# A graph layer's maximum: node table in two float32r parts, one group in seven picked by TensorE, four gather buffers

**Trace summary.** How to read it: one execution, slowest core, us unless ns; L and a number is a source line. 1 busy time by engine, 2 the same in 40 slices (tenths; PEclk the granted TensorE clock), 3 DMA queues, 4 the chain that set the end, 5 groups by cost and what they waited for, 6 DMA issues and landing times.

```text
span 3638.4 us, 79374 instructions
## 1 busy us (share of the span) xinstructions
PE 3140.1 (86%) x22288; PEld 2261.8 (62%) x22288; DVE 2231.0 (61%) x6415; ACT 1318.6 (36%) x3403; POOL 2524.1 (69%) x2661
## 2 busy tenths in 40 slices
PE   3399999999489999975999999999999999999983
PEld 1188888888488989875455555555555555555543
DVE  5688888886400000028677777777777777777767
ACT  5366666665200000004333333333333333333330
POOL 4566666665477777773777777777777777777765
PEclk9999999999699999987999999999999999999996
DMA  7354555545356555552555555555555555555552
GB/s 204 104 172 165 175 174 175 174 169 176 97 184 211 196 203 187 209 159 58 135 148 145 145 145 147 146 145 147 147 145 147 147 148 144 146 145 146 146 136 71
DMA packets 291048, 560.67 MB, mean 154 GB/s; under 512 B 65717, under 2 KB 178610, under 8 KB 282978
## 3 DMA queue, kind: packets, MB, share of 16 engines
q1 hardware_dynamic: 204082, 376.46, 31.4%
q0 software_dynamic: 86832, 182.82, 20.6%
HBM read 344.93 MB, written 214.10 MB: 154 GB/s over the span
## 4 chain that ended last, share of the span: by engine, by line
PE 61%; issue 10%; DMA 9%; POOL 8%; DVE 7%; ACT 4%; DVEq 1%; ACTq 0%; SPq 0%; POOLq 0%
PE bank_d L1166 22%; PE bank_a L1053 12%; PE bank_a L1028 9%; POOL got L743 7%; DMA got<-table,idx_win 7%; PE bank_d L1041 6%; PE bank_c L1075 4%; PE bank_b L1134 3%; PE bank_a L1142 2%; ACT got L901 2%; PE bank_c L1142 2%; DMA region<-dst_rows,head_idx 1%; DVE region L1511 1%; PE bank_b L1067 1%; DVE scan L1477 1%
## 5 line engine op out<-in xcount | busy, mean ns | idle before, releaser
L743 POOL DMA_INDIRECT got<-table,idx_win x1452 | 1376.6, 948 | 486.7 <-issue 370.3
L1166 PE MATMUL bank_d<-region 128*128 128x512 bf16 x5880 | 1354.9, 384 | 0.0
L743 POOL DMA_INDIRECT got<-table,idx_turn x992 | 945.0, 953 | 466.9 <-issue 309.3
L1166 PEld LDWEIGHTS bank_d<-region 128*128 128x128 bf16 x5880 | 583.0, 99 | 633.6 <-issue 29.8
L1568 DVE TENSOR_SCALAR region<-bank_d 128x512 bf16<-128x512 bf16 x1960 | 704.3, 412 | 55.0 <-PE bank_d L1166 36.0
L901 ACT ACTIVATE got<-got,wgt_t 128x128 f32<-128x128 f32 x1452 | 463.7, 390 | 308.2 <-DMA got<-table,idx_win 307.0
L895 ACT COPY rows<-bank_b 128x512 f32<-128x512 f32 x403 | 235.9, 585 | 829.2 <-PE bank_b L1134 823.8
L1579 DVE TENSOR_TENSOR_SCAN scan<-mask,scan,bank_a 128x512 f32<-128x512 bf16 x241 | 308.1, 1278 | 192.4 <-PE bank_a L1142 192.0
L1511 DVE TENSOR_SCALAR region<-bank_d,cell_t 128x294 bf16<-128x294 bf16 x1116 | 402.8, 361 | 0.0
L1075 PE MATMUL bank_c<-region 128*128 128x294 bf16 x1116 | 326.9, 293 | 60.3 <-DVE region L1511 58.7
L1470 DVE TENSOR_TENSOR_SCAN scan<-region,scan,bank_d 128x96 f32<-128x96 bf16 x60 | 24.8, 414 | 550.9 <-PE bank_d L1041 549.4
(11 more groups left out here) (189 smaller groups left out, 3088.8 us busy)
## 6 DMA issues: line engine op xcount, KB each, us to landing
scan_rows<-rows SPq DMA_DIRECT2D x403, 256.0 KB
mask<-max_mask SPq DMA_DIRECT2D x363, 128.0 KB
kept_counts<-region SPq DMA_DIRECT2D x16, 2646.0 KB
region<-kept_counts SPq DMA_DIRECT2D x16, 2646.0 KB
kept_counts<-xin SPq DMA_DIRECT2D x15, 2646.0 KB
xin<-kept_counts SPq DMA_DIRECT2D x15, 2646.0 KB, 10.0
got<-table,idx_win POOLq DMA_INDIRECT x1452
got<-table,idx_turn POOLq DMA_INDIRECT x992
```

Of the source, the lines that this page charges most:

```text
L743: nc.gpsimd.indirect_dma_start(got[:, s, c, :], None, table[k][:, :], bass.IndirectOffsetOnAxis(ap=window[:, c:c + 1], axis=0))\
L1166: a = nc.tensor.matmul(pick_bank, parts[:, n, t, :], hot_src[:, t % HOTS, :], start=(t == 0 and n == 0), stop=(t == TILES - 1 and n == 2))
```

**Timings so far.**

| | before |
|---|---|
| time, median of 3 | 3639.63 us (3638.58 to 3640.69) |
| profiled execution, time | 3640.16 us |
| profiled execution, span | 3638.4 us |
| TensorE busy | 3140.1 us, 86% |
| VectorE busy | 2231.0 us, 61% |
| ScalarE busy | 1318.6 us, 36% |
| GpSimd busy | 2524.1 us, 69% |

**Computes.**

```
def _L1_gnn_ref(x, edge_index, edge_weight, pool_w, pool_b, final_w, final_b):
    src, dst = (edge_index[0], edge_index[1])
    msg = x[src] * edge_weight[:, None]
    pooled = jax.nn.relu(msg @ pool_w.T + pool_b)
    aggregate = jax.ops.segment_max(pooled, dst, num_segments=x.shape[0])
    aggregate = jnp.maximum(aggregate, 0.0)
    h = jnp.concatenate([x, aggregate], axis=-1)
    return jax.nn.relu(h @ final_w.T + final_b)
...
x = _layernorm(x + _L0_gnn_ref(...), axis=-1)
x = _layernorm(x + _L1_gnn_ref(...), axis=-1)
```

**Patch.**

- The table of pass 2 is kept as `halves`, two float32r parts (4 bytes each) instead of three bf16 parts. `hot_src`, the matrix of ones and zeros, is float32r too; the PSUM row that VectorE compares stays bf16. Each tile takes two matmuls instead of three.
- One group in seven is picked (`BLEND` 6), not one in ten. A loop turn holds two picks (14 groups): 28 turns, 11 groups left over, all gathered. Before: 40 turns of ten, 3 left over.
- Four gather buffers and masks instead of three (`RING`).
- Splitting the table takes one copy and one subtraction per step instead of two copies and two subtractions.
- In the preparation, VectorE makes masks and spans after the loads of the destination rows have been taken, not before; the 20-odd small operations that find each node's last edge (`find_last`) run inside the first pass. The first gather windows of passes 1 and 2 are written earlier, and so are the first digits of pass 2.

```diff
-BLEND = 9
+BLEND = 6
+PICKS = 2
+ROUND = PICKS * (BLEND + 1)
 MIXED = -(-EDGES // GE)
-BLENDS = MIXED // (BLEND + 1)
-SPARE = MIXED - BLENDS * (BLEND + 1)
-RING = 3
+BLENDS = MIXED // ROUND
+SPARE = MIXED - BLENDS * ROUND
+RING = 4
...
+        halves = sb("halves", [P, 2, TILES, F], F32R)
+        hot_src = sb("hot_src", [P, HOTS, GE], F32R)
...
-        hot_src = part([P, HOTS, GE], BF16)
...
-        turn_bank = [bank_a[:, 0, :], bank_a[:, 1, :], bank_c[:, 0, :]]
+        turn_bank = [bank_a[:, 0, :], bank_a[:, 1, :], bank_c[:, 0, :], bank_c[:, 1, :]]
         pick_bank = bank_d[:, 0, :]
         digits = bank_d[:, 1, :].bitcast(BF16)[:, 0:GE]
...
                             for t in share(q):
-                                pe.wait_ge(hot_made, i * TILES + t + 1)
-                                for n in range(3):
-                                    a = nc.tensor.matmul(pick_bank, parts[:, n, t, :], hot_src[:, t % HOTS, :],
-                                                         start=(t == 0 and n == 0), stop=(t == TILES - 1 and n == 2))
+                                pe.wait_ge(hot_made, pick * TILES + t + 1)
+                                for n in range(2):
+                                    a = nc.tensor.matmul(pick_bank, halves[:, n, t, :], hot_src[:, t % HOTS, :],
+                                                         start=(t == 0 and n == 0), stop=(t == TILES - 1 and n == 1))
                                 a.then_inc(hot_used, 1)
...
-            between = [prepare_offsets, prepare_masks, prepare_max_mask, prepare_span]
+            between = [prepare_offsets]
             between += [lambda n=n: take(n) for n in range(BLOCKS)]
-            between += [prepare_low, prepare_cell, prepare_columns]
+            between += [prepare_masks, prepare_max_mask, prepare_low, prepare_cell, prepare_span, prepare_columns]
...
-                def y_rest_of(i):
+                def y_low_of(i):
                     dve.wait_ge(y_hi, i + 1)
-                    nc.vector.tensor_tensor(rest[:, :, :], tab[:, :, :], parts[:, 0, bass.ds(i * TG, TG), :],
-                                            ALU.subtract).then_inc(y_rest, 1)
-
-                def y_low_of(i):
-                    dve.wait_ge(y_mid, i + 1)
-                    nc.vector.tensor_tensor(parts[:, 2, bass.ds(i * TG, TG), :], rest[:, :, :],
-                                            parts[:, 1, bass.ds(i * TG, TG), :], ALU.subtract).then_inc(y_done, 1)
+                    nc.vector.tensor_tensor(halves[:, 1, bass.ds(i * TG, TG), :], tab[:, :, :],
+                                            halves[:, 0, bass.ds(i * TG, TG), :].bitcast(F32),
+                                            ALU.subtract).then_inc(y_done, 1)
```

More of the change, by code:

```diff
@@ L74 @@
 F32 = mybir.dt.float32
+F32R = mybir.dt.float32r
 BF16 = mybir.dt.bfloat16
@@ L108, in program @@
         words = max(words, second)
-        region = sb("region", [P, words])
+        with ExitStack() as lent:
+            region = lent.enter_context(nc.sbuf_tensor("region", [P, words], F32))
+        halves = sb("halves", [P, 2, TILES, F], F32R)
+        hot_src = sb("hot_src", [P, HOTS, GE], F32R)
+        sb("region_end", [P, words - 2 * TILES * F - HOTS * GE])
         xin = sb("xin", [P, TILES, F])
@@ L161, in program @@
         mask_row = part([P, GE], BF16)
-        assert taken[0] <= 3 * TILES * F // 2 + TILES * DC // 2
+        assert taken[0] <= words - TG * F - TG * 6
+        taken[0] = words - TG * F - TG * 6
+        xn = part([P, TG, F])
+        stats = part([P, TG, 6])
         src_t = sb("src_t", [P, EB], U32)
@@ L313, in program @@
         win_ready = sems("win_ready", 3)
-        gathered = [sems(f"gathered{k}_", SLOTS) for k in range(3)]
+        gathered = [sems(f"gathered{k}_", (SLOTS, SLOTS, RING)[k]) for k in range(3)]
         scaled = sem("scaled")
         turned = sems("turned", 3)
-        mask_here = [sems(f"mask_here{k}_", SLOTS) for k in range(3)]
+        mask_here = [sems(f"mask_here{k}_", (SLOTS, SLOTS, RING)[k]) for k in range(3)]
         scanned = sems("scanned", 3)
@@ L320, in program @@
         rows_ready = sems("rows_ready", 3)
-        stored = [sems(f"stored{k}_", SLOTS) for k in range(3)]
+        stored = [sems(f"stored{k}_", (SLOTS, SLOTS, 2)[k]) for k in range(3)]
         hot_ready = sems("hot_ready", 1)
@@ L398, in share, with place @@
         def share(q):
-            return range(TILES * q // BLEND, TILES * (q + 1) // BLEND)
+            return range(TILES * (q % BLEND) // BLEND, TILES * (q % BLEND + 1) // BLEND)
+        def place(q):
+            return q + q // BLEND
         def mixed_stores(b):
-            return 16 * (BLENDS * (BLEND + 1) // 2 + (SPARE + 1 - b) // 2)
+            return 16 * (BLENDS * ROUND // 2 + (SPARE + 1 - b) // 2)
         def turn_pairs(eng, body):
@@ L632, in rest, with picked_rows @@
-                    def rest():
-                        first_group = BLENDS * (BLEND + 1)
-                        window(BLENDS * BLEND, 0, first_group)
-                        for q in range(-1, SPARE):
+                        load_mask(first_group + place(q + RING - 1), (q + RING - 1) % RING)
+                    def picked_rows(g, n):
+                        wait(sp, blend_scanned, n)
+                        sp.dma_start(weight_row[:, :], w[0:1, bass.ds(g * GE, GE)].to_broadcast([P, GE]))\
+                          .then_inc(weight_here, 16)
+                        sp.dma_start(mask_row[:, :], m[0:1, bass.ds(g * GE, GE)].to_broadcast([P, GE]))\
+                          .then_inc(mask_row_here, 16)
@@ new lines, in body @@
+                    def body(i, first):
+                        first_group = i * ROUND
+                        for q in range(PICKS * BLEND):
+                            window(i * PICKS * BLEND + q, q, first_group)
+                            if q % BLEND == 1:
+                                picked_rows(first_group + place(q + BLEND - 1) - 1, i * PICKS + q // BLEND)
+                            if not (first and q == 0):
+                                store(first_group + place(q) - 1, (place(q) - 1) % 2)
+                            if q % BLEND == BLEND - 1:
+                                store(first_group + place(q), place(q) % 2)
@@ L636, in rest @@
+                    def rest():
+                        first_group = BLENDS * ROUND
+                        for q in range(SPARE - RING + 1):
+                            wait(sp, scanned[k], BLENDS * PICKS * BLEND + q)
+                            load_mask(first_group + q + RING - 1, (q + RING - 1) % RING)
+                            store(first_group + q - 1, (q - 1) % 2)
+                        for q in range(SPARE - RING, SPARE):
                             store(first_group + q, q % 2)
@@ L777, in body @@
                     def body(i, first):
-                        for q in range(BLEND):
-                            group(i * BLEND + q, q)
+                        for q in range(PICKS * BLEND):
+                            group(i * PICKS * BLEND + q, q)
                     def rest():
                         for q in range(SPARE):
-                            group(BLENDS * BLEND + q, q)
+                            group(BLENDS * PICKS * BLEND + q, q)
                     blends(pool, body, rest)
@@ L905, in body @@
                     def body(i, first):
[L906 to L913, removed]
+                        first_group = i * ROUND
+                        for q in range(PICKS * BLEND):
+                            scale(first_group + place(q), q, i * (PICKS * BLEND // RING) + q // RING + 1)
+                            at = place(q) - 1
+                            if not (first and q == 0):
+                                keep_rows(first_group + at, at % 2, i * (ROUND // 2) + at // 2)
+                            if q % BLEND == BLEND - 1:
+                                keep_rows(first_group + at + 1, (at + 1) % 2, i * (ROUND // 2) + (at + 1) // 2)
                     def rest():
-                        first_group = BLENDS * (BLEND + 1)
+                        first_group = BLENDS * ROUND
                         for q in range(SPARE):
-                            scale(first_group + q, q, BLENDS * (BLEND // RING) + q // RING + 1)
-                            keep_rows(first_group + q - 1, (q - 1) % 2, BLENDS * ((BLEND + 1) // 2) + (q - 1) // 2)
+                            scale(first_group + q, q, BLENDS * (PICKS * BLEND // RING) + q // RING + 1)
+                            keep_rows(first_group + q - 1, (q - 1) % 2, BLENDS * (ROUND // 2) + (q - 1) // 2)
                         q = SPARE - 1
-                        keep_rows(first_group + q, q % 2, BLENDS * ((BLEND + 1) // 2) + q // 2)
+                        keep_rows(first_group + q, q % 2, BLENDS * (ROUND // 2) + q // 2)
                     blends(act, body, rest)
@@ L946, in back @@
                     if k == 0:
```

(170 more changed lines are left out.)

80 lines of the change are left out of this document (17 added, 63 removed).

**Forecast.** Before, GpSimd's gathers were taken to bound pass 2, with TensorE close behind; after, VectorE's comparisons. 56 x 43.5 - 40 x 44.9 = +640 us, left-over groups +40, preparation and split -15: 4305 us, between 3560 and 4420.

**Outcome.** New time over old: 1.1308, so slower.

The changed kernel takes 4115.01 us (median of 4 runs, 4111.91 to 4117.18) beside 3640.16 us (4 runs) for the kernel before: a ratio of 1.1308, 95% interval [1.1294, 1.1322]. The profiled execution's span grew from 3638.4 to 4112.2 us.

The account below looks back on a forecast made before the run.

Parts of the forecast that it names:

- GpSimd bounds before, with TensorE close behind, and the change lightens both: Pass 2: GpSimd paced ten groups at 44.9 us, TensorE 93% busy; six gathers now need 30 us, pick matmuls 23 us.
- The comparison at 0.63 us: Pass 2, VectorE: each comparison writing four bytes instead of two takes 0.27 us more, 0.63 us, or 31 us per pick.
- 43.5 us per seven groups: Pass 2, VectorE's turn: comparisons 31 us, scans 9, windows, digits and product some 2, waits 1.5; VectorE sets the pace.
- 1.5 us of waits: Pass 2: waits between engines, added to VectorE's work per seven groups, 1.5 us.
- The left-over groups: +40 us: End of pass 2: eight more left-over groups at 5 us each add 40 us.
- -15 us from preparation and the shorter split: Preparation and table split: moved operations, 1.9 us each, and the shorter split save 15 us together.
- The other side: Pass 2: comparisons keep 0.36 us, VectorE needs 30 us, GpSimd bounds again, near 3560 us; faster had chance 0.27.

**Why the prediction held.**

The prediction was 4305 us, between 3560 and 4420, with 0.70 for slower; measured 4115.01. The direction and the mechanism were right, the size was too large by 190 us.

**The main cause.** In the kernel before, the comparisons of a pick read a two-byte row in PSUM and write a two-byte row to SBUF, 412 ns for 512 columns. The change makes the written row float32r, four bytes. The same unedited line then takes 675 ns, 0.606 us in a row instead of 0.359, and there are 49 of them per seven groups instead of per ten. VectorE became the engine that sets the pace: 98% busy, 40.5 us per seven groups, where GpSimd's gathers need 30. Pass 2 grew by 491.7 us. With two bf16 parts instead of two float32r parts, and as many picks, the kernel took 3553.5 us; with bf16 matmuls but comparisons still written four bytes wide, 4111.9 us; with float32r matmuls but comparisons of half the columns, 412 ns each, 3621.7 us.

The Trainium skill (VectorE: DVE Perf Modes, What auto-detection actually checks) says that the packed mode of two elements a cycle needs every tensor of the instruction to be 16-bit. The runs agree, for a mixed case that the trace of before did not hold: 16-bit source and destination in 411 to 412 ns, 16-bit source and 32-bit destination in 675 to 676 ns, float32 and float32r alike.

**GpSimd bounds before, with TensorE close behind, and the change lightens both: right, but without use.** With 16 groups fewer to gather, GpSimd was expected to need 30 us per seven groups. In the changed kernel GpSimd stands idle instead, 563 of 1900 us until VectorE has written the next window. With comparisons back in bf16 the seven groups did take 30.3 us, but the chain of waits of that run goes for 61.5% through TensorE's matmuls of the picks. In the kernel before, the chain from 2000 to 3400 us gives them 46.5%, and the gathers and their transfers 24.1%. So TensorE was nearer than "close behind": the two were about even, and which of them set the pace before is not settled.

**The comparison at 0.63 us: right to 4%.** I took the mixed case as near to a PSUM copy with four bytes on both sides (685 ns). It took 675 ns and 0.606 us in a row: 29.7 us per pick, not 31. I had also said that none of my rows showed a mixed case. One did, the other way round: an operation that reads int32 and writes bf16 took 1891 ns for 1664 columns, beside 1884 for one with four bytes throughout, and it pointed to the same outcome.

**43.5 us per seven groups: too much by 3.0, the term that was mis-sized.** I had added up one VectorE turn of seven groups: comparisons, scans, small operations, waits. In the trace of the changed kernel, per seven groups (1900 us / (1125 / 24) = 40.5 us): comparisons 29.7, scans 8.9, and windows, digits and the product 2.6, 41.2 in all, where I had 31 + 9 + 2 = 42. But their busy stretches overlap: VectorE's union is 1853.99 of 1900 us, 39.6 us per seven groups, 1.6 less than the sum. And I had added 1.5 us of waits, where VectorE stood idle for 1.0. I added single durations and waits as if every instruction stood alone. 56 x 3.0 = 168 us, most of the 190.

**The left-over groups: +40 us, too much by 22.** I reckoned eleven gathered groups at the end at 5 us each, against three before. Pass 2 without its turns is 2320.2 - 56 x 40.53 = 50.5 us after and 1828.5 - 40 x 44.9 = 32.5 us before, 18 us apart. When the last pick's scan ended (3971.6 us), two of the eleven groups were already gathered and a third was half gathered, and ScalarE scaled the first of these groups 2.9 to 3.8 us apart, not 5.

**-15 us from preparation and the shorter split: the sum right by luck, the place wrong.** 18.0 us were won before pass 2, but none in the preparation: the first gather of pass 0 starts at 130.2 us, and at 129.2 before. They came at the node steps. Those after pass 0 took 54 us from the first copy of the table to the last instead of 67, those after pass 1, with the split in two parts, 64 instead of 70, and the first gather of pass 2 came 2 us sooner behind them; small shifts in passes 0 and 1 make up the rest. No run here undoes one of these edits alone, so which of them won what stays open.

**The other side.** I named 3560 us for the case that the comparisons keep 0.36 us. The kernel with two bf16 parts, which has that, took 3553.5 us. With float32r matmuls and comparisons of half the columns it is 68 us more: TensorE then sets the pace, at 0.249 us a matmul. I had priced it at the old 0.231, and so left that term out.

**What to carry to other kernels.**

When a buffer's type changes for one engine's sake, look up who writes it: here TensorE needed a third fewer matmuls, and VectorE paid for it, on a line that the diff does not touch. Count each engine's work per turn at the new type and the new rate before choosing the rate: 49 comparisons of 0.6 us fit beside eleven groups and not beside seven. And where a type's benefit and cost are on different engines, run both halves alone; a fast writer with the slow reader and a slow writer with the fast reader name the cause in two runs.

**What was not expected of the hardware.**

A float32r matmul of 128x512 costs nearly what a bf16 one does: 0.249 us of busy time with comparisons of half the columns, beside 0.229 with two bf16 parts, though its weight load takes 192 ns and not 99. The loads mostly hide beside the matmuls: of 1300 us with float32r, all of TensorE's loads together were busy 1000.8 and its matmuls 1205.0, so at least 905 us of loading ran beside a matmul.

The Trainium skill (TensorE: Matmul & The Clock Gate, Weight-path perf modes — Fast Weight Load (FWL) and DoubleRow) says that the fast weight load is on for 128 weights when the type is not FP32. The two load times agree with that, if float32r is counted as FP32 there; no run tests it, and the float32 loads of the transposes, 140 to 143 ns in the same runs, lie between the two.

A fourth gather buffer left the pace of indirect DMAs where it was, at 1.249 us each with one group in eleven picked, beside 1.248 with three buffers: 0.94 us busy and 0.30 us idle between two of them, of which the trace puts most down to issue.
